# A two-layer graph kernel: the restart of each tile pair, bank by bank and in half passes

### What does this kernel compute?

```python
h = (x @ W.T).reshape(n, H, D)                      # H = 8, D = 16
a_src = einsum('nhd,hd->nh', h, attn_src)
a_dst = einsum('nhd,hd->nh', h, attn_dst)
attn = a_src[:, None, :] + a_dst[None, :, :] + adj[:, :, None] * edge_W[:, 0] + edge_b
attn = where(adj[:, :, None] > 0, attn, -inf)
attn = where(attn >= 0, attn, 0.2 * attn)
attn = softmax(attn, axis=1)
y = einsum('ijh,jhd->ihd', attn, h).reshape(n, 128) @ fuse_W.T + fuse_b
x = layernorm(x + relu(layernorm(y) * ln_g + ln_b))
# second layer: masked softmax of adj * (x @ H_v)[None, :], times x, residual, layernorm
```

### What was edited?

The raw-edge matmul and the head matmul of a restart are interleaved by bank: bank 0 gets its raw edges and its first head, then bank 1. Two semaphores tell of them, and VectorE makes the first head's score tile in two passes of 512 columns. Both no-edge passes stand ahead of slot 0's score instead of one ahead of slot 0 and one ahead of slot 1. The early gather, which ended in slot 15 with two of its eight parts, now takes two in slot 13 and two in slot 14, and slot 15 has none.

```diff
-EARLY = {9: (0,), 10: (1,), 11: (2,), 12: (3,), 13: (4,), 14: (5,), 15: (6, 7)}
+EARLY = {9: (0,), 10: (1,), 11: (2,), 12: (3,), 13: (4, 5), 14: (6, 7)}
...
-            def raw_edges(m, q, r):
+            def head_half(ib, q, h, b):
+                return nc.tensor.matmul(z_ps[:, q, b, :], pick_sb[b * HP:b * HP + QT, h, :],
+                                        q_rows[b * HP:b * HP + QT, ib * IB + b * HALF:ib * IB + (b + 1) * HALF],
+                                        start=False, stop=True, skip_group_check=True)
+            def first_head(ib, m, q, r):
                 pe.wait_ge(adj_arrived[r], m * 16 + 16)
-                for b in range(NH):
-                    last = nc.tensor.matmul(z_ps[:, q, b, :], id_4[:, :], adj_in[:, r, b * HALF:(b + 1) * HALF], start=True, stop=True)
-                last.then_inc(adj_mm, 1)
+                nc.tensor.matmul(z_ps[:, q, 0, :], id_4[:, :], adj_in[:, r, 0:HALF], start=True, stop=True)
+                head_half(ib, q, 0, 0).then_inc(first_half_mm, 1)
+                nc.tensor.matmul(z_ps[:, q, 1, :], id_4[:, :], adj_in[:, r, HALF:IB], start=True, stop=True).then_inc(adj_mm, 1)
+                head_half(ib, q, 0, 1).then_inc(z_mm, 1)
...
                     if h == 0:
-                        raw_edges(m, q, r + q)
-                    next_head(ib, q, h)
+                        first_head(ib, m, q, r + q)
+                    else:
+                        next_head(ib, q, h)
...
+                    if s == 0:
+                        for n in range(2):
+                            dve.wait_ge(score_ready, SC0 + kp * SLOTS + n - 1)
+                            no_edges(m + (r + 2) // AHEAD, (r + 2 + n) % AHEAD)
                     if h == 0:
-                        dve.wait_ge(score_ready, SC0 + kp * SLOTS + q - 1)
-                        no_edges(m + (r + 2) // AHEAD, (r + 2 + q) % AHEAD)
                         dve.wait_ge(abs_ready, k + 1)
...
+                    def scores(lo, hi, z):
+                        return nc.vector.scalar_tensor_tensor(out=weights[:, q, h, lo:hi], in0=z,
+                                                              scalar=low_d[:, bass.ds((jt + q) * H + h, 1)],
+                                                              in1=vals[:, r + q, bass.ds(sign[h] + lo, hi - lo)],
+                                                              op0=ALU.max, op1=ALU.subtract)
+                    if h == 0:
+                        dve.wait_ge(first_half_mm, k + 1)
+                        scores(0, HALF, z_ps[:, q, 0, :])
+                        dve.wait_ge(z_mm, kp * SLOTS + s + 1)
+                        scores(HALF, IB, z_ps[:, q, 1, :]).then_inc(score_ready, 1)
+                    else:
+                        dve.wait_ge(z_mm, kp * SLOTS + s + 1)
+                        scores(0, IB, z_ps[:, q, :, :].rearrange("p b n -> p (b n)")).then_inc(score_ready, 1)
```

More of the change, by code:

```diff
@@ L191, in gnn_kernel @@
         z_mm = sem("z_mm")
+        first_half_mm = sem("first_half_mm")
         score_ready = sem("score_ready")
@@ L422, in _ @@
             pe.wait_ge(setup_ready, 1)
-            def raw_edges(m, q, r):
+            def head_half(ib, q, h, b):
[3 more added lines that the diff above has]
+            def first_head(ib, m, q, r):
                 pe.wait_ge(adj_arrived[r], m * 16 + 16)
-                for b in range(NH):
-                    last = nc.tensor.matmul(z_ps[:, q, b, :], id_4[:, :], adj_in[:, r, b * HALF:(b + 1) * HALF], start=True, stop=True)
-                last.then_inc(adj_mm, 1)
+                nc.tensor.matmul(z_ps[:, q, 0, :], id_4[:, :], adj_in[:, r, 0:HALF], start=True, stop=True)
+                head_half(ib, q, 0, 0).then_inc(first_half_mm, 1)
+                nc.tensor.matmul(z_ps[:, q, 1, :], id_4[:, :], adj_in[:, r, HALF:IB], start=True, stop=True).then_inc(adj_mm, 1)
+                head_half(ib, q, 0, 1).then_inc(z_mm, 1)
             def next_head(ib, q, h):
                 for b in range(NH):
-                    last = nc.tensor.matmul(z_ps[:, q, b, :], pick_sb[b * HP:b * HP + QT, h, :],
-                                            q_rows[b * HP:b * HP + QT, ib * IB + b * HALF:ib * IB + (b + 1) * HALF],
-                                            start=False, stop=True, skip_group_check=True)
+                    last = head_half(ib, q, h, b)
                 last.then_inc(z_mm, 1)
```

### Where does the old version spend its time?

One profiled execution on the slowest core, in us unless ns is written; L12 is line 12 of the kernel. 1 busy time (PEld: TensorE's weight loads), 2 busy tenths in 40 slices (PEclk: granted clock), 3 DMA queues, 4 the chain that ended last, 5 costly groups with the idle time before them and its releaser, 6 DMA issues.

```text
span 1847.4 us, 37951 instructions
## 1 busy us (share of the span) xinstructions
PE 1516.2 (82%) x13078; PEld 638.7 (35%) x13078; DVE 1589.2 (86%) x1611; ACT 1498.5 (81%) x1541; POOL 389.8 (21%) x407
## 2 busy tenths in 40 slices
PE   4888888888888888888888888888888353999896
PEld 3222222222222222222222222222222132999896
DVE  4899999999999999999999999999999377676666
ACT  2889999999889999999899999998899333767765
POOL 2222222222222222222222222223222001000000
PEclk8899999999999999999999999999999787999998
DMA  4111111111111111111111111111110202787674
GB/s 147 44 57 46 45 45 45 46 46 47 58 55 45 45 45 46 46 46 47 58 55 45 45 46 46 46 45 48 60 52 23 57 0 91 259 270 255 230 259 137
DMA packets 45066, 144.73 MB, mean 78 GB/s; under 512 B 5016, under 2 KB 10008, under 8 KB 44952
## 3 DMA queue, kind: packets, MB, share of 16 engines
q1 hardware_dynamic: 44952, 143.89, 23.5%
q10 hardware_dynamic: 64, 0.13, 0.0%
HBM read 141.31 MB, written 2.69 MB: 78 GB/s over the span
## 4 chain that ended last, share of the span: by engine, by line
PE 39%; DVE 35%; issue 20%; ACT 2%; DVEq 2%; DMA 1%; SPq 0%; ACTq 0%; POOL 0%; POOLq 0%
DVE big L811 29%; PE ps L428 13%; PE ps L537 11%; PE ps L448 8%; PE ps L434 6%; DVEq L809 2%; ACT big L666 1%; DVE stat L963 1%; DVE big L1041 1%; ACT big L687 0%; DVE big L1061 0%; DVE big L973 0%; DVEq L811 0%; PE ps L403 0%; PE ps L411 0%
## 5 line engine op out<-in xcount | busy, mean ns | idle before, releaser
L811 DVE SCALAR_TENSOR_TENSOR big<-ps,low_d,fifth 128x1024 f32<-128x1024 f32 x1024 | 1232.6, 1276 | 89.3 <-PE ps L434 89.3
L587 ACT ACTIVATE big<-big,w_exp 128x1024 f32<-128x1024 f32 x1024 | 1151.7, 1144 | 138.4 <-DVE big L811 114.5
L448 PE MATMUL ps<-big,h_tile 128*32 128x256 f32 x8192 | 644.7, 393 | 2.3 <-ACT big L587 2.3
L434 PE MATMUL ps<-q_rows,pick_sb 24*128 24x512 bf16 x2048 | 399.6, 387 | 198.0 <-DVE big L811 198.0
L348 POOL TENSOR_TENSOR fifth<-fifth,adj_in 128x1024 f32<-128x1024 f32 x130 | 307.9, 2368 | 685.3 <-DVE fifth L731 685.3
L434 PEld LDWEIGHTS ps<-q_rows,pick_sb 24*128 24x128 bf16 x2048 | 96.2, 91 | 721.3 <-DVE big L811 595.1
L428 PE MATMUL ps<-adj_in,id 128*128 128x512 f32 x512 | 254.0, 619 | 0.0
L448 PEld LDWEIGHTS ps<-big,h_tile 128*32 128x32 f32 x8192 | 169.5, 108 | 233.4 <-issue 219.2
L537 PE MATMUL ps<-fifth,big 128*128 (+1 forms) x2048 | 237.6, 280 | 14.3 <-DVE big L1041 14.2
L537 PEld LDWEIGHTS ps<-fifth,big 128*128 128x128 f32 x2048 | 236.2, 196 | 16.4 <-issue 15.3
L1041 DVE SCALAR_TENSOR_TENSOR big<-agg,big 128x1024 f32<-128x1024 f32 x128 | 153.8, 1223 | 81.9 <-ACT big L687 81.4
(11 more groups left out here) (108 smaller groups left out, 267.9 us busy)
## 6 DMA issues: line engine op xcount, KB each, us to landing
adj_in<-adjT SPq DMA_DIRECT2D x130, 512.0 KB, 3.4
agg<-adjT SPq DMA_DIRECT2D x128, 512.0 KB, 4.5
big<-xT SPq DMA_DIRECT2D x4, 512.0 KB, 5.6
out<-big SPq DMA_DIRECT2D x8, 256.0 KB, 4.9
big<-pick SPq DMA_DIRECT2D x1, 512.0 KB, 7.1
q_rows<-part_dram SPq DMA_DIRECT2D x2, 192.0 KB
rows_sb<-rows SPq DMA_DIRECT2D x1, 256.0 KB, 8.2
part_dram<-big SPq DMA_DIRECT2D x4, 48.0 KB
```

The source lines that it names most:

```text
L434: last = nc.tensor.matmul(z_ps[:, q, b, :], pick_sb[b * HP:b * HP + QT, h, :], q_rows[b * HP:b * HP + QT, ib * IB + b * HALF:ib * IB + (b ...
L448: last = nc.tensor.matmul(acc[c * HP:(c + 1) * HP, g, b, half * QUART:(half + 1) * QUART], h_tile[:, q, g * HG + c, :], weights[:, q, g * ...
L587: nc.scalar.activation(weights[:, q, h, :], weights[:, q, h, :], ACT.Exp, scale=w_exp[:, h:h + 1]).then_inc(weight_ready, 1)
L811: nc.vector.scalar_tensor_tensor(out=weights[:, q, h, :], in0=z_ps[:, q, :, :].rearrange("p b n -> p (b n)"), scalar=low_d[:, bass.ds((jt ...
```

### How fast was the old version?

| | |
|---|---|
| median of three runs | 1849.69 us (1846.68 to 1850.27) |
| the profiled execution: time, span | 1849.2 us, 1847.4 us |
| TensorE busy | 1516.2 us (82%) |
| VectorE busy | 1589.2 us (86%) |
| ScalarE busy | 1498.5 us (81%) |
| GpSimd busy | 389.8 us (21%) |
| L811, score pass, VectorE | 1024 of 1276 ns, 89.3 us idle before them, released by TensorE's L434 |
| L587, exponential, ScalarE | 1024 of 1144 ns, 138.4 us idle before them |
| L428, raw edges, TensorE | 254.0 us busy |
| L434, head rows, TensorE | 399.6 us busy, 198.0 us idle before them, released by L811 |
| chain that ended last | TensorE 39%, VectorE 35%, issue 20% |

### What did the forecast say?

VectorE sets the pace inside a pair, TensorE at the restart. Gains of 0.45 us a pair less 0.2 lost leave 0.25, 16 us over 64 pairs: 1849.7 becomes about 1834 us, between 1819 and 1851.

### Did it help?

New time over old: 1.015, so slower.

The change takes 1877.35 us (median of 4 runs, 1874.88 to 1877.98) where the kernel before takes 1849.82 beside it: the ratio is 1.015, 95% interval 1.0132 to 1.0168, 27.5 us slower. The profiled execution took 1874.88 us, its span is 1873.1.

What follows compares the result with a forecast made beforehand.

Steps and rivals of the forecast that it cites:

- I estimate 0.1 us lost per tile: TensorE at a restart: head matmuls standing alone between raw matmuls lose 0.1 us per tile, 0.2 a pair, 13 us in all.
- The strongest way to the other side: TensorE's restart: each lone head matmul costs the 0.32 us both took, 0.64 a pair more; 1862 us; chance of slower 0.11.
- The third score's start decides: VectorE at a pair's restart: the gain is what score 2 starts earlier, together 0.45 us a pair, 28 us over 64.
- the waits seen on VectorE aren't the gain by themselves: VectorE's waits for heads at a restart: removing them isn't the gain; score 2's earlier start is.
- The early gather: Without the gather in front of the restart, TensorE starts about 0.15 us earlier; slots 13 and 14 just fit their slack.
- The half passes: Score 1 on VectorE ends about 0.6 us earlier, so score 2 waits for its own head alone: 0.29 us more.
- the forecast counted 0.37: VectorE at the restart: a score starts 0.37 us behind its head's end; score 2 could start at 1010.88 after 1010.51.
- The second no-edge pass ahead of the first score: VectorE before score 0: its time, like the two halves' longer time, falls into time VectorE waited anyway.

### Why was the prediction wrong?

I forecast 1834 us, between 1819 and 1851; it took 1877.35. The direction was wrong because one term of the sum, the price of the new order on TensorE, was far too small.

**The main cause.** A tile's restart is two raw-edge matmuls (float32, all 128 rows) and two matmuls of its first head (bfloat16, 24 rows), one of each for each bank. Bank by bank it takes TensorE 2.75 us instead of 2.23, and TensorE is what sets when the third score of a pair can start. That order alone, put into the old kernel, cost 65.8 us (1914.3 against 1848.5), 1.03 us for each of 64 pairs; the old order put back into the change, with all its other parts kept, brought the time to 1848.33, level with the kernel before.

**The step that failed: "I estimate 0.1 us lost per tile".** It was 0.52. The trace of the kernel before showed that the two head matmuls, 0.39 us each, fit in 0.32 when side by side, but it showed none alone, and the 0.1 was a guess. Two costs stand in its place. Without their overlap the heads take 0.2 us a tile more: taken from the same partitions, in the old order, they cost the kernel 26.3 us. The Trainium skill's page "TensorE: Matmul & The Clock Gate", Part 3, says that small matmuls placed in different 32x32 tiles of the array run concurrently. The trace agrees: 0.32 us for the pair, whose rows stand 32 partitions apart, against 0.54 when both used the same rows. The second cost wasn't in the sum at all: TensorE changes four times a tile between raw edges and heads instead of twice. With two more such changes, the overlap kept and just 32 head columns moved forward, the old kernel took 39.7 us more, 0.31 us a tile. The two costs, each measured by itself, make 66.0 us; the interleaving as a whole made 65.8.

What makes a change cost that much stays open. The page "TensorEngine Tiling (Array Packing)" of the Trainium skill, under Key Properties, says that a change of tiling mode drains TensorE; the 0.31 us agree with it but don't single it out. At each change the records also show a weight load that starts only with the first matmul of its kind and not beside the matmuls ahead of it, 0.19 us for the raw edges and 0.09 for a head, together 0.28. A change of type isn't needed for the raw edges to pay their part: in the kernel before they take 1.91 us behind float32 matmuls (the early gather) and 1.92 behind the bfloat16 heads. No run parts a drain from an unhidden load.

**The strongest way to the other side, 1862 us,** named the right mechanism, a head that stands alone. By the records its 0.32 us a tile is even what the lone heads took more than the pair (0.31 each, against 0.32 for both; some 0.1 of it is the price of the changes). It left out what the raw edges lost, 0.21 us a tile: 1.06 for each bank by itself against 1.91 for two in a row.

**What held.** The third score's start decides, and the waits seen on VectorE aren't the gain by themselves: its wait for the heads was 89.3 us before and 93.6 in the change, and 76.4 with the old order put back, at the old time. The early gather was put at 0.15 us a pair; alone it won 6.6 us, 0.10 a pair. The half passes were put at 0.29 us a pair and won 0.50 in the interleaved order (59.8 us over the kernel before with whole passes, 27.5 with halves). By the records most of that surplus is that the third score started 0.20 us behind its head's end, where the forecast counted 0.37. That part of the win was luck. The gain can be had only together with the interleaving: in the old order both banks are ready at once, and there two halves of the second score take 1.32 us to the next score instead of 1.19, which eats what the gather wins. With the measured sizes the sum reads 1.03 - 0.50 - 0.10 = 0.43 us a pair lost, the 27.5 us; the 0.50 is itself taken from the change's time, so this is bookkeeping and no proof. The second no-edge pass ahead of the first score cost next to nothing, as forecast, by difference: it and the gather together won 6.0 us, the gather alone 6.6. It wasn't run alone.

### What carries over to other kernels?

Before matmuls of different shapes are interleaved so that a reader can start on half the result, price the order on TensorE itself: where TensorE's chain sets the stage, a pair that overlaps, torn apart, and the added changes between the kinds cost more here (65.8 us together) than half passes won (32.2). When no trace shows an instruction in the new company, the range must hold a bad price for it, and a tiny instruction put at that place measures it. The part that merely took work out from in front of the restart was the only one that paid on the old kernel by itself.

### What was not expected of the hardware?

A change to another kind of matmul and back costs 0.31 us a tile even for 32 columns, and the records put most of it on the float32 matmuls beside it: 1.06 us for a bank standing alone, 0.955 in a row of two. A bank alone takes that 1.06 us whether TensorE had been idle just before it (0.54 us) or came straight from a head, so its length doesn't come from the matmul ahead of it. The time from a head's recorded end to the score pass that waits for it isn't constant: 0.35 to 0.37 us for the first pass of the first two scores of a pair where that pass waited, 0.15 for the second half pass of the second score, 0.20 for the third score (1009.13 to 1009.33). The reason stays open; the ends of matmuls are modelled in the records, so it may lie there.
